# Attention pipeline in a new order over eight steps, with four payload sets and the normalized row copied by ScalarE

### What is the reference?

```python
x = x + tanh(g_xattn[0]) * xattn(layernorm(x), ctx_768, Wq, bq, Wk, bk, Wv, bv, Wo, bo)   # 16 heads of 8, 77 keys
x = x + tanh(g_ffn[0]) * ffn(layernorm(x), router_w, router_bias, gate_w, up_w, down_w, sgate_w, sup_w, sdown_w)

def ffn(x, ...):                      # E = 32 experts, TOPK = 4, H = 128
    logits = flat @ router_w.T + router_bias
    topk_scores, topk_idx = top_k(softmax(logits), 4)
    topk_scores = topk_scores / topk_scores.sum(-1)
    h = silu(flat @ gate_w[e]) * (flat @ up_w[e])
    out = sum over the four experts of topk_scores * (h @ down_w[e])
    return out + silu(flat @ sgate_w.T) * (flat @ sup_w.T) @ sdown_w.T
```

### What was edited?

The operations of the attention half are cut into small functions of a batch m, and each engine's step calls them in another order and for other batches. The pipeline spans batches i+2 down to i-6 (before: i+2 to i-3); the loop has three more steps in all. `payload` and `slot` have four sets, `prod` two. DVE writes the normalized row once (128 elements for each partition instead of 512), and ACT copies it to the other three places. The destination index stays in `payload` and is advanced in place; `idxf`, the cast copy of the indices, is gone. The two halves of the differences have semaphores of their own.

```diff
+FIRST, LAST, FULL, SETS = -2, 6, 12, 4
...
-        payload = sb("payload", [128, 2, TOPK, ROW])
+        payload = sb("payload", [128, SETS, TOPK, ROW])
...
-        prod = sb("prod", [128, TOPK, E])
+        prod = sb("prod", [128, 2, TOPK, E])
...
-            for i in range(-2, 4):
-                step(i, i % 2, lambda k, i=i: 0 <= i + k < B)
-            with eng.Fori(1, B // 4 - 1) as j:
+            for i in range(FIRST, FULL):
+                step(i, i % 4, lambda k, i=i: 0 <= i + k < B)
+            with eng.Fori(FULL // 4, B // 4 - 1) as j:
                 for u in range(4):
-                    step(4 * j + u, u % 2, lambda k: True)
-            for i in range(B - 4, B + 3):
-                step(i, i % 2, lambda k, i=i: 0 <= i + k < B)
+                    step(4 * j + u, u, lambda k: True)
+            for i in range(B - 4, B + LAST):
+                step(i, i % 4, lambda k, i=i: 0 <= i + k < B)
...
+            def next_index(m, v):
+                need(pool, sent[v], upto(m, v, 64, SETS))
+                need_first(pool, pidx_d, m - 3)
+                field = payload[:, v, :, D:D + 1].rearrange("p k o -> p (k o)").bitcast(I32)
+                nc.gpsimd.tensor_tensor(field, field, steps4[:, :], ALU.add).then_inc(pidx_d, 1)
...
+            def scatter_rows(m, v):
+                need(pool, pidx_d, m + 1)
+                need(pool, copies_d, m + 1)
+                need_first(pool, slot_d, m + 1)
+                for k in range(TOPK):
+                    nc.gpsimd.indirect_dma_start(
+                        x_rows, bass.IndirectOffsetOnAxis(ap=slot[:, v, k:k + 1], axis=0),
+                        payload[:, v, k, :], None).then_inc(sent[v], 16)
...
+            def copies(m, v):
+                need(act, x2_d, m + 1)
+                nc.scalar.copy(payload[:, v, 1:TOPK, 0:D],
+                               payload[:, v, 0:1, 0:D].broadcast_to([128, TOPK - 1, D])).then_inc(copies_d, 1)
...
+            def normed2(m, v):
+                need(dve, rs2_d, m + 1)
+                need(dve, sent[v], upto(m, v, 64, SETS))
+                nc.vector.tensor_scalar(payload[:, v, 0, 0:D], x_all[:, bass.ds(m * D, D)],
+                                        mv2[:, 0:1], rs2[:, :], ALU.subtract, ALU.mult).then_inc(x2_d, 1)
...
-                    need(dve, sent[u], upto(m, u, 64))
-                    nc.vector.tensor_scalar(payload[:, u, :, 0:D], xi.unsqueeze(1).broadcast_to([128, TOPK, D]),
-                                            mv2[:, 0:1], rs2[:, :], ALU.subtract, ALU.mult).then_inc(x2_d, 1)
```

More of the change, by code:

```diff
@@ L357, in _ @@
             sp.wait_ge(t_padded2, 16 * (E - PADS_SP))
-            for u in range(2):
-                sp.wait_ge(sent[u], 64 * (B // 2))
+            for u in range(SETS):
+                sp.wait_ge(sent[u], 64 * (B // SETS))
             firsts = numbers(sp, tab_sb, 0, U3, XROWS - 128)
@@ L401, in _ @@
             pool.wait_ge(s_cst, 16)
-            nc.gpsimd.tensor_copy(dest[:, 1, :], cst[:, C_DEST:C_DEST + TOPK]).then_inc(s_dest0, 1)
+            for v in range(SETS):
+                nc.gpsimd.tensor_copy(payload[:, v, :, D:D + 1].rearrange("p k o -> p (k o)").bitcast(I32),
+                                          cst[:, C_DEST + v * TOPK:C_DEST + (v + 1) * TOPK])
+            nc.gpsimd.tensor_copy(steps4[:, :], cst[:, C_STEP:C_STEP + TOPK]).then_inc(s_dest0, 1)
             nc.gpsimd.memset(pad[:, :], 0.0).then_inc(s_pad, 1)
@@ L430, in step @@
[L430 to L449, removed]
@@ new lines, in deviation1, with scale1, evacuate_xnT @@
+            def deviation1(m, v):
+                need(act, mv1_d, m + 1)
+                need(act, xn_d, m - 1)
+                nc.scalar.activation(lv1[:, v:v + 1], mv1[:, v, 1:2], ACT.Ln, bias=eps[:, :]).then_inc(lv1_d, 1)
+            def scale1(m, v):
+                need(act, lv1_d, m + 1)
+                nc.scalar.activation(rs1[:, v:v + 1], lv1[:, v:v + 1], ACT.Exp, scale=-0.5).then_inc(rs1_d, 1)
+            def evacuate_xnT(m, v):
+                need(act, xnT_p, m + 1)
+                need(act, q_p, m - 1)
+                nc.scalar.copy(xnT[:, v, :], ps_f[:, 0:T]).then_inc(xnT_d, 1)
@@ new lines, in evacuate_q, with evacuate_v @@
+            def evacuate_q(m, v):
+                need(act, q_p, m + 1)
+                need(act, s_p, 2 * (m - 1))
+                nc.scalar.activation(qT[:, v, :], ps_f[:, 0:T], ACT.Identity, bias=bq_s[:, :],
+                                     scale=HD ** -0.5).then_inc(q_d, 1)
+            def evacuate_v(m, v):
+                need(act, vt_p, m + 1)
+                need(act, pv_p, FILLS * (m - 1))
+                nc.scalar.copy(vt[:, v, :, :, 0:GH * HD],
+                               ps_f[:, 0:CH * D].rearrange("p (c g d) -> p c g d", c=CH, g=NG))
+                for n in range(2):
+                    rows = slice(64 * n, 64 * n + TAIL)
+                    r = nc.scalar.copy(vtail[rows, v, :, n, 0:GH * HD],
+                                       ps_f[rows, CH * D:(CH + 1) * D].rearrange(
+                                           "p (g m d) -> p g m d", m=2, d=GH * HD)[:, :, n, :])
+                r.then_inc(vt_d, 1)
@@ new lines, in relu, with relu_tails @@
+            def relu(m, v, n):
+                p = prob[:, v, 2 * n:2 * n + 2, 0:128 * CH]
+                need(act, (diff0_d, diff1_d)[n], m + 1)
+                nc.scalar.activation(p, p, ACT.Relu, scale=-1.0).then_inc((relu0_d, relu1_d)[n], 1)
+            def relu_tails(m, v):
+                need(act, diff0_d, m + 1)
+                need(act, diff1_d, m + 1)
+                need(act, pt_p, FILLS * (m - 1))
+                nc.scalar.activation(ptail[:, v, :, 0:TAIL], prob[:, v, :, 128 * CH:GK], ACT.Relu,
+                                     scale=-1.0).then_inc(tails_d, 1)
@@ new lines, in fill, with evacuate_oT @@
+            def fill(m, f):
+                n = 4 if f < FILLS - 1 else NG // 2
+                need(act, pt_p, FILLS * m + f + 1)
+                need(act, pv_p, FILLS * (m - 1) + f + 1)
+                nc.scalar.activation(pT[:, f, 0:n, :].rearrange("p a b -> p (a b)"), ps_p[:, 0:n * T], ACT.Exp,
+                                     scale=-1.0).then_inc(pt_d, 1)
+            def evacuate_oT(m):
+                need(act, oT_p, m + 1)
+                need(act, y_p, m)
+                nc.scalar.copy(oT[:, :], ps_b[:, 0:T]).then_inc(oT_d, 1)
@@ new lines, in deviation2, with scale2, evacuate_x2T @@
+            def deviation2(m):
+                need(act, mv2_d, m + 1)
+                need(act, x2_d, m)
+                nc.scalar.activation(lv2[:, :], mv2[:, 1:2], ACT.Ln, bias=eps[:, :]).then_inc(lv2_d, 1)
+            def scale2(m):
+                need(act, lv2_d, m + 1)
+                nc.scalar.activation(rs2[:, :], lv2[:, :], ACT.Exp, scale=-0.5).then_inc(rs2_d, 1)
+            def evacuate_x2T(m):
+                need(act, x2T_p, m + 1)
+                need(act, lg_p, m)
+                nc.scalar.copy(x2T[:, :], ps_b[:, 0:T]).then_inc(x2T_d, 1)
+                nc.scalar.copy(x2T_all[:, bass.ds(m * T, T)], ps_b[:, 0:T]).then_inc(x2Ta_d, 1)
@@ new lines, in step @@
+            def step(i, u, has):
+                if has(0):
+                    evacuate_q(i, u % 2)
+                if has(-6):
+                    copies(i - 6, (u - 6) % SETS)
+                if has(-1):
+                    relu(i - 1, (u - 1) % 2, 0)
+                if has(-2):
+                    fill(i - 2, 0)
+                if has(-4):
+                    deviation2(i - 4)
+                if has(-1):
+                    evacuate_v(i - 1, (u - 1) % 2)
+                if has(-4):
+                    scale2(i - 4)
+                if has(-1):
+                    relu_tails(i - 1, (u - 1) % 2)
+                if has(2):
+                    deviation1(i + 2, u % 2)
+                if has(-2):
+                    fill(i - 2, 1)
+                if has(-4):
+                    evacuate_x2T(i - 4)
+                if has(2):
+                    scale1(i + 2, u % 2)
+                if has(-5):
+                    exponents(i - 5)
@@ L511, in step @@
                 if has(-1):
-                    fill(0)
+                    relu(i - 1, (u - 1) % 2, 1)
+                if has(-2):
+                    fill(i - 2, 2)
                 if has(1):
[L514 to L520, removed]
@@ new lines, in residual, with statistics2 @@
+            def residual(m):
+                xm = x_all[:, bass.ds(m * D, D)]
+                need(dve, y_p, m + 1)
+                need(dve, xb_d, m + 1)
+                nc.vector.scalar_tensor_tensor(out=xm, in0=ps_b[:, 0:D], scalar=tg[:, 0:1], in1=xm,
+                                               op0=ALU.mult, op1=ALU.add).then_inc(x1_d, 1)
+            def statistics2(m):
+                need_first(dve, x1_d, m + 1)
+                nc.vector.bn_stats(st2[:, :], x_all[:, bass.ds(m * D, D)]).then_inc(st2_d, 1)
@@ new lines, in gates, with slot_sums, slots @@
```

(191 more changed lines are left out.)

441 lines of the change are left out of this document (134 added, 307 removed).

### Where does the old version spend its time?

How to read it: one execution, slowest core, us unless ns; L and a number is a source line. 1 busy time by engine, 2 the same in 40 slices (tenths; PEclk the granted TensorE clock), 3 DMA queues, 4 the chain that set the end, 5 groups by cost and what they waited for, 6 DMA issues and landing times.

```text
span 1046.8 us, 27382 instructions
## 1 busy us (share of the span) xinstructions
PE 906.9 (87%) x6880; PEld 743.1 (71%) x6880; DVE 737.8 (70%) x2490; ACT 542.7 (52%) x1925; POOL 670.5 (64%) x937
## 2 busy tenths in 40 slices
PE   4988888888888888988895599989899899899785
PEld 2777777777777677777673478878888788789453
DVE  3788888988888898888785245645555455456498
ACT  3666677777766776777662234434434344344111
POOL 1267777777676777777665177777777776777300
PEclk9999999999999999999986789989999899899998
DMA  5111111111111111111212687788888887877497
GB/s 151 49 36 38 34 37 34 37 37 39 34 34 34 37 37 37 37 34 34 64 37 74 184 266 239 231 250 248 239 257 254 246 251 228 245 241 211 140 391 272
DMA packets 129108, 140.77 MB, mean 134 GB/s; under 512 B 25868, under 2 KB 110457, under 8 KB 129074
## 3 DMA queue, kind: packets, MB, share of 16 engines
q1 hardware_dynamic: 111090, 105.41, 34.0%
q0 software_dynamic: 17472, 33.87, 9.2%
q10 hardware_dynamic: 512, 1.07, 0.5%
HBM read 102.18 MB, written 42.31 MB: 138 GB/s over the span
## 4 chain that ended last, share of the span: by engine, by line
PE 31%; issue 18%; DMA 16%; DVE 16%; POOL 11%; SPq 6%; POOLq 1%; ACT 0%; DVEq 0%; ACTq 0%
DMA x_rows<-payload,slot 12%; POOL x_rows L447 10%; PE ps L1088 5%; PE ps L1080 4%; PE ps L1082 4%; PE ps L1098 4%; PE ps L1114 3%; DVE payload L760 3%; PE ps L1104 3%; PE ps L1073 2%; DVE kvbd L686 2%; SPq L274 2%; DVE moe L889 2%; DMA y_rows<-y_sb,xin 2%; SPq L338 1%
## 5 line engine op out<-in xcount | busy, mean ns | idle before, releaser
L461 POOL DMA_INDIRECT y_rows<-y_sb,xin x288 | 283.2, 983 | 119.7 <-issue 68.6
L447 POOL DMA_INDIRECT x_rows<-payload,slot x256 | 251.3, 982 | 134.1 <-DVE slot L771 71.9
L592 ACT ACTIVATE sg<-ps 128x128 f32<-128x128 f32 x288 | 79.9, 278 | 149.2 <-PE ps L1082 144.6
L851 DVE TENSOR_SCALAR y_sb<-ps,xin 128x128 f32<-128x128 f32 x288 | 100.0, 347 | 75.3 <-PE ps L1088 72.6
L845 DVE TENSOR_TENSOR hT<-sg,ps 128x128 f32<-128x128 f32 x288 | 82.9, 288 | 95.4 <-ACT sg L592 91.8
L950 PE MATMUL ps<-vt,pT 128*128 128x108 f32 x1024 | 144.0, 285 | 0.0
L950 PEld LDWEIGHTS ps<-vt,pT 128*128 128x128 f32 x1024 | 128.9, 197 | 11.3 <-issue 11.1
L1088 PE MATMUL ps<-moe,hT 128*128 128x128 f32 x576 | 120.9, 293 | 2.7 <-DVE hT L845 1.9
L587 ACT COPY xT<-ps 128x128 f32<-128x128 f32 x288 | 75.4, 262 | 85.5 <-PE ps L1073 85.4
L1080 PE MATMUL ps<-xT,moe 128*128 128x128 f32 x576 | 115.7, 284 | 0.0
L1082 PE MATMUL ps<-xT,moe 128*128 128x128 f32 x576 | 115.6, 284 | 0.0
(11 more groups left out here) (136 smaller groups left out, 1933.5 us busy)
## 6 DMA issues: line engine op xcount, KB each, us to landing
moe<-in_experts SPq DMA_DIRECT2D x288, 192.0 KB
xin<-x_rows SPq DMA_DIRECT2D x288, 65.0 KB
moe<-y_rows SPq DMA_DIRECT2D x16, 1024.0 KB, 8.9
y_rows<-y_sb,xin POOLq DMA_INDIRECT x288
x_rows<-payload,slot POOLq DMA_INDIRECT x256, 2.4
out<-x_all SPq DMA_DIRECT2D x16, 256.0 KB, 6.5
ctx_sb<-in_ctxT SPq DMA_DIRECT2D x64, 29.2 KB
x_rows<-x_rows ACTq DMA_DIRECT2D x16, 65.0 KB, 2.6
```

The lines of the kernel that those rows point to most:

```text
L447: nc.gpsimd.indirect_dma_start(x_rows, bass.IndirectOffsetOnAxis(ap=slot[:, v, k:k + 1], axis=0), payload[:, v, k, :], None).then_inc(sent ...
L461: nc.gpsimd.indirect_dma_start(y_rows, bass.IndirectOffsetOnAxis(ap=xin[:, u, D:D + 1].bitcast(U32), axis=0), y_sb[:, u, :], None, bounds_ ...
L851: nc.vector.tensor_scalar(y_sb[:, u % U3, :], ps_dn[u % 2][:, 0:D], xin[:, u % U3, D + 1:ROW], None, ALU.mult).then_inc(y_d[u % PER], 1)
```

### How fast was the old version?

| | before |
|---|---|
| median of 3 runs (lowest to highest) | 1057.62 us (1056.16 to 1058.04) |
| the profiled execution, its own time | 1048.59 us |
| its span | 1046.8 us |
| PE busy | 906.9 us (87%) |
| DVE busy | 737.8 us (70%) |
| ACT busy | 542.7 us (52%) |
| GpSimd (POOL) busy | 670.5 us (64%) |
| DMA queue of the scatters and gathers by GpSimd | 17472 packets, 33.87 MB |
| granted TensorE clock, mean | 0.953 |

### What was expected?

Bound by engine sums, PE and GpSimd at 7.2 us, about 7.5 us a batch: 45 us less over 64 batches, 18 more for three steps, at most 2 less for the table; 29 less, 1029 us, range 1008 to 1056.

### Faster or slower?

The kernel now needs 3.1% less time.

| | before | after |
|---|---|---|
| median of 4 runs (lowest to highest) | 1056.89 us (1054.35 to 1058.04) | 1023.61 us (1021.81 to 1025.19) |
| ratio, 95% interval | | 0.9688 (0.9661 to 0.9715) |
| span of the profiled execution | 1046.8 us | 1020.0 us |
| PE / DVE busy | 906.9 / 737.8 us | 884.4 / 756.0 us |
| ACT / GpSimd busy | 542.7 / 670.5 us | 552.0 / 645.9 us |

The change takes 33.3 us off the medians and 26.8 us off the two profiled spans. In the 14 runs of the kernel before that stand beside the experiments, a time of 1043.7 us went with a mean granted clock of 0.966 and one of 1054.9 us with 0.942; the four runs of the kernel after lie at 0.959 to 0.965.

A forecast was written before the change was run, and what follows sets the result against it.

The forecast's parts named there:

- What closes the loop is the two sets.: Attention half, 8.21 us a batch: DVE may write payload again only after the last scatter lands, 2.40 us later.
- What remains are the engines' own sums: Attention half with four sets: PE and GpSimd at 7.2 us each, some waits between them, about 7.5 us a batch.
- ACT's copy: Attention half: ACT gains a copy of perhaps 0.5 us and stays near 6.3 us a batch.
- DVE's sum: Attention half: DVE sheds about 0.35 us of the 575 ns write and 181 ns cast, leaving some 6.7 us.
- 0.7 us in each of 64 batches: Attention half: the faster pace over all 64 batches takes off 45 us.
- The three added steps: Three more steps ahead of the first scatter, at some 6 us each: 18 us more.
- the table of tiles being ready earlier: Between last scatter and expert half: the table is ready earlier against the last scatter, 2 us less at most.
- The way to a slower end: Shared PSUM bank of keys, values, queries, transposes: new loop between PE, DVE and ACT, 8.3 us a batch, 1080 us.

### Why was the prediction right, and where it was not?

**The outcome.** Forecast were 1029 us, 1008 to 1056, faster with a chance of 0.83; the measured median is 1023.6 us. The direction and the size were right. The pace in the loop, from which most of the sum was made, was not, and the size came out by luck: two errors of opposite sign.

**The main cause.** The kernel before went around in a ring, a closed path of waits that joined GpSimd's four scatters to DVE's slots within one step. The change takes it apart: it gives the landing of the scatters more room with four sets, and it makes the product one step before its sum. In the traces this pays ahead of the hardware loop above all. Of the 26.8 us between the two spans 20.7 are won up to the 17th batch; in the 44 rounds behind it, all in the loop, another ring closes at 8.09 us and 6.2 us are won.

That the ring was what held the old order was shown in the old order. With four payload sets alone the kernel took 1037.0 us against 1049.2 us of the kernel before beside it, and the 44 rounds stayed at 8.22 us each. With GpSimd's product moved to the front of its step as well, and nothing else, it took 1014.9 us against 1052.1 us, and the rounds took 7.78 us. Together this is 3.5% (ratio 0.9615 to 0.968), and the whole change is 3.1% (0.9661 to 0.9715). Both of these kernels also write out four steps more ahead of the loop, whose share of the 3.5% was not separated; the step from 8.22 to 7.78 us is free of it. The product moved with two sets only, and the new order with two sets, were not run.

**"What closes the loop is the two sets."** This was half of it. In the kernel before the landing did end last in the chain of waits, and DVE stood idle for it for 0.6 us. But in the round around 412 us GpSimd's product ended at 412.57 us, 0.17 us after DVE's write of the row had begun, and behind it came the same sums, the same cast and the same 0.8 us to the next scatter. Without the landing the old order still needed 8.22 us a batch over the 44 rounds, against 8.23. A wait that ends last by a few tenths hides the next one.

**"What remains are the engines' own sums", about 7.5 us a batch.** This is the step that failed. The terms were fair: DVE shed 0.23 us on the row and 0.18 us on the cast (0.35 forecast in all), and ACT's copy takes 0.504 us (0.5 forecast). DVE's sum was written as 6.7 us, though 7.2 less 0.35 is 6.85; once the new ring is open DVE works 7.0 us a batch and PE 6.9 (7.2 forecast), and most rounds take 7.06 us. But the new order closed a ring of its own, 8.09 us a batch over 44 rounds: four scatters, GpSimd's bias add, DVE's clamp, two differences, slots, 0.9 us, scatters. DVE's clamp of 16 maxima a token, 0.17 us of work, is held for 1.1 us in three rounds of four, until the bias add has ended. With the maxima read from PSUM instead of SBUF, and nothing else changed, the clamp takes 0.16 us, the round 7.23 us and the kernel 983.5 us; with the slots cast ahead of the differences the kernel takes 988.4 us. Against the kernel after that is some 40 and 35 us which the new order gave away; in the traces the last scatter ends 39.3 and 35.1 us sooner.

When the clamp is held can be read from the traces of the four kernels in the new order that clamp from SBUF (the kernel after, the one with the slots ahead, the one without the copy by ACT, the one with the loop from step 8). In them 140 clamps begin beside the last of the four scatters of a batch. The 11 that begin up to 0.29 us behind its start take 0.16 to 0.18 us. The 129 that begin 0.37 us or more behind it last 0.59 to 1.20 us: through the rest of the scatter, through the bias add behind it, and in some rounds through the product too. So the scatter holds the clamp in its later part, and GpSimd's next operation still goes ahead of the waiting clamp. Beside an earlier scatter of the four, with another one behind it, as in the old order, 12 of 13 clamps that began 0.51 to 0.71 us into the scatter took 0.22 to 0.42 us and ended with it, and all others took 0.16 to 0.20 us.

The Trainium skill, page "SBUF — State Buffer", section "Who interferes with whom", says that a DVE `tensor_scalar` can use a port pair that DVE and GpSimd share, and that whoever issues first has it for its whole instruction while the other is blocked. The Trainium skill, page "VectorE: DVE Perf Modes", section "Mode 2×_2P — use both read ports for one tensor", asks for SBUF operands for this. The traces agree in that the clamp ended 0.12 us behind the bias add, 0.04 us behind the centering when it met that one, and was never held with its source in PSUM. They differ for the scatter: a clamp 0.29 us behind its start was not held, so the scatter does not keep the clamp out for its whole 0.97 us, and the measurement decides. What it does in its later part, no run here shows.

**Why the time came out right all the same.** The forecast took 45 us off by 0.7 us in each of 64 batches. Measured between the traces are 31.4 us: 20.7 up to the 17th batch, where rounds of mostly 6.6 to 7.3 us replaced rounds of 6.9 to 9.4, 6.2 in the 44 rounds behind it, 4.6 in the last three. Part of the first figure is that twelve steps, 0 to 11, are written out instead of four before the slow loop begins: with only eight steps written out (counted from 0), the kernel took 1027.6 us, 4.0 more, and its last scatter ended 4.9 us later. The three added steps were put at 18 us, some 6 us each. They did take 5.5 to 5.6 us each, but the other steps at the end of the pipeline, mostly 7.5 to 7.7 us before, took 5.6 to 6.2 after, so from the 64th batch to the last scatter only 10.3 us were added. The stretch between the last scatter and the first expert tile shrank by 4.0 us, where the table of tiles being ready earlier was put at 2. A pace that was forecast too good in the loop was made up by a fill that won more than forecast and a drain that cost less: that is luck.

**The way to a slower end.** The prediction named a ring through the PSUM bank of keys, values and queries at 8.3 us. No such wait is among the long ones of the trace. A ring of 8.05 us did close, elsewhere.

**The row written once and copied by ACT.** Undone by itself, with DVE writing all four places again, the kernel took 1030.5 us, 6.8 us more than the kernel after, and its last scatter ended 7.2 us later. By these two figures this part is a small share of the 33 us; the kernel before took 7.7 us less beside that run than beside the kernel after, so by ratios to it the share comes out larger (0.9837 against 0.9688). Order and sets are the rest, and were not undone one by one in the new order.

### What carries over to other kernels?

When a chain of waits names one wait as what closes a pipeline's ring, look for the other ways around the same engines and write down when each of them is ready; removing the last only pays up to the next. Here more buffers alone gave 1.1%, and one operation moved on top of them brought it to 3.5%. After a reordering compare the mean time of each small operation with its old one: a record that has grown from 0.17 to 1.14 us is a wait that the busy share hides, and an engine that looks 96% full is then not full. Keep tiny DVE operations between GpSimd's work and its next input out of the ring, or give them a source in PSUM.

### What did the runs show of the hardware?

- A clamp of 128x16 from SBUF to SBUF on DVE takes 0.17 us alone and up to 1.20 us beside GpSimd's work; from PSUM to SBUF it took 0.16 us in every one of the 44 rounds, give or take 0.01.
- Beside a GpSimd scatter of 0.97 us with the bias add behind it, the clamp ran free when it began up to 0.29 us behind the scatter's start and was held past the bias add when it began 0.37 us or more behind it. The record shows the held time as busy time of DVE.
- A scatter of 128 rows by GpSimd takes 0.97 us to issue (0.98 on average), 0.30 us lie between two, and its data has landed 2.4 us after its issue began (median of the kernel before); beside DVE's write of 512 elements one took 1.05 us.
- From DVE's cast of the slots to GpSimd's first scatter, in the kernel before, 0.28 us go by in steps that are written out and 0.82 us in steps of the loop.
